# Convolution tables made beside the last experts, their sums in the mixer's stage, and two thresholds on ScalarE for the first eight experts

## The diff under test

The steps of the convolution's tables leave the first search. One piece or one octet is now made beside each of the experts 33 to 44: Pool takes its steps between its gather and its scatter, and ScalarE its exponential behind the expert's activations. The sums over the states (the taps) and the addition of D are now made on PE in the mixer's stage, with 16 pairs of matmuls into two banks, copied by ScalarE; the store of the taps follows there, and the first write of `h3` waits for it, since the taps are kept in `h3`'s place. The turns of the exponentials by token (PE and ScalarE) move from between the cuts to behind the last one. In the search of group 0 ScalarE counts two thresholds and VectorE one; all other groups keep two on VectorE. Group 1's turn of the slots and its sums of exponentials move on PE from before the first expert to between its hidden matmuls.

```diff
 
 CONV_CH = 8
 CONV_Q = D // 4 // CONV_CH
-CONV_PARTS = 5 + 2 * (CONV_Q + 3) + 1
+CONV_FROM = EX - 3 - 4 - CONV_Q
 CUTS = 2 * LEVELS
 HOT = 8
...
+        def on_act(g):
+
+            return 2 if g == 0 else 1
...
+        def conv_part(e):
+
+            part = e - CONV_FROM
+            if 0 <= part < 4:
+                return "into", part
+            if 4 <= part < 4 + CONV_Q:
+                return "octet", part - 4
+            return None, None
 
...
+            for two in range(2):
+                for key in range(2):
+                    low = (0.5 * 4.0 ** LEVELS + 0.5, 0.5)[key]
+                    for j in range(3):
+                        by_act = j >= 2 - two
+                        m = pool.memset(first_cuts[:, two, key, j:j + 1], (low - (j + 1) * top) if by_act else (j + 1) * top - low)
...
+            def conv_steps(e):
+                kind, q = conv_part(e - 1)
                 if kind == "into":
                     if q == 0:
                         pool.wait_ge(ld_conv, 16 * 14)
@@ -1262,24 +1263,23 @@
                         pool.tensor_tensor(b4[:, :], b4[:, :], c4[:, :], ALU.mult).then_inc(step.sem, 1)
                         pool.wait_ge(step.sem, step.up())
                         pool.tensor_scalar(minus_b4[:, :], b4[:, :], -1.0, None, ALU.mult).then_inc(step.sem, 1)
-                        bc = step.up()
+                        pool.wait_ge(step.sem, step.up())
                     piece = into[:, 4 * q:4 * q + 4, :]
                     pool.wait_ge(into_exp, q + 1)
                     pool.tensor_scalar(piece, piece, back_sign[:, 0:1], None, ALU.mult)
-                elif half == 0 and q < CONV_Q:
+                elif kind == "octet":
+                    chs = chs_of(q)
+                    pw = outof[:, chs, :]
+                    pool.wait_ge(powers, q + 1)
+                    pool.tensor_scalar(tile_power[:, chs], pw[:, :, 0], 1.0, None, ALU.mult).then_inc(step.sem, 1)
+                    pool.wait_ge(step.sem, step.up())
+                    pool.tensor_tensor(pw[:, :, 0::2], pw[:, :, 0::2], view(b4[:, chs], [1, CH], [0, P // 2 + 1]), ALU.mult)
+                    pool.tensor_tensor(pw[:, :, 1::2], pw[:, :, 1::2], view(minus_b4[:, chs], [1, CH], [0, P // 2]), ALU.mult)
+                kind, q = conv_part(e)
+                if kind == "octet":
                     chs = chs_of(q)
                     pool.tensor_tensor(outof[:, chs, :], view(a4[:, chs], [1, CH], [0, P + 1]),
                                        view(steps[:, :], [0, CH], [1, P + 1]), ALU.mult).then_inc(exponents, 1)
-                elif half == 1 and 1 <= q < CONV_Q + 1:
...
                     fetch(e + 3)
+                conv_steps(e)
                 if e >= 2:
                     scatter(e - 2)
...
-                if 3 <= n < 3 + NGROUP:
-                    turn_exp(n - 3)
-                for part in conv_parts(n):
-                    conv_steps(part)
             sum_rows(0)
+            for g in range(3):
+                turn_exp(g)
             turn_slots(0)
+            for g in range(3, NGROUP):
+                turn_exp(g)
             for piece in range(PIECES):
                 compact(0, piece)
-                if piece < len(CONV_REST):
-                    conv_steps(CONV_REST[piece])
             sum_exp(0)
             sum_rows(1)
-            turn_slots(1)
-            sum_exp(1)
             turn(0)
             for e in range(EX + 2):
                 if e + 1 < EX:
@@ -1491,6 +1471,10 @@
                 if e < EX:
                     for j in range(SK):
                         hidden(e, j)
+                        if e == 0 and j == 1:
+                            turn_slots(1)
+                        if e == 0 and j == 5:
+                            sum_exp(1)
...
+            def conv_steps(e):
+                kind, q = conv_part(e)
                 if kind == "into":
                     if q == 0:
                         act.wait_ge(ld_conv, 16 * 14)
                         act.wait_ge(conv_made, 1)
                     piece = into[:, 4 * q:4 * q + 4, :]
                     act.activation(piece, piece, ACT.Exp, scale=back[:, 0:1]).then_inc(into_exp, 1)
-                elif half == 0 and q >= 3:
-                    act.wait_ge(states_summed, q - 2)
-                    for i in range(2):
-                        at = (q - 3) * CH + 4 * i
-                        m = act.activation(taps[:, at:at + 4, :], ps[(OUT, BACK)[i]][0:4, :].rearrange("g (m l) -> g m l", m=4), ACT.Copy)
-                    m.then_inc(taps_copied, 1)
-                elif half == 1 and q < CONV_Q:
+                elif kind == "octet":
                     chs = chs_of(q)
                     act.wait_ge(exponents, q + 1)
                     act.activation(outof[:, chs, :], outof[:, chs, :], ACT.Exp).then_inc(powers, 1)
 
             def count(g, n):
                 act.wait_ge(cut_ready, cut(g, n) + 1)
-                act.activation(junk_a[:, g % 2, :], (kh, k2)[n // LEVELS][:, g % 2, :], ACT.Sign, bias=cuts[:, g % 2, 2:3], scale=1.0,
-                               accum_out=counts[:, g % 2, 2:3]).then_inc(counted_a, 1)
+                for j in range(3 - on_act(g), 3):
+                    m = act.activation(junk_a[:, g % 2, j - 1, :], (kh, k2)[n // LEVELS][:, g % 2, :], ACT.Sign, bias=cuts[:, g % 2, j:j + 1],
+                                       scale=1.0, accum_out=counts[:, g % 2, j:j + 1])
+                m.then_inc(counted_a, 1)
...
-                elif e == 0:
-                    act.wait_ge(st_taps, 16)
...
-                if 4 <= n < 4 + NGROUP:
-                    by_token(n - 4)
-                for part in conv_parts(n):
-                    conv_steps(part)
-            for part in CONV_REST:
-                conv_steps(part)
+            for g in range(NGROUP):
+                by_token(g)
...
+                conv_steps(e)
...
-                for j in range(2):
+                for j in range(3 - on_act(g)):
...
+            def signs():
+                dve.wait_ge(conv_made, 1)
+                dve.tensor_scalar(odd[:, :], odd[:, :], 1, None, ALU.bitwise_and).then_inc(conv_signs, 1)
+                dve.wait_ge(conv_signs, 1)
+                dve.tensor_copy(back_sign[:, :], odd[:, :]).then_inc(conv_signs, 1)
+                dve.wait_ge(conv_signs, 2)
+                dve.tensor_scalar(back_sign[:, :], back_sign[:, :], -2.0, 1.0, ALU.mult, ALU.add).then_inc(conv_signs, 1)
...
-            exp_sums(1)
...
+                if e == 0:
+                    exp_sums(1)
...
+                if e == CONV_FROM:
+                    signs()
...
+            def pe_taps():
+
+                for n in range(2 * NQ):
+                    bank = ps[TAPS[n % 2]]
+                    if n >= 2:
+                        pe.wait_ge(taps_copied, n - 1)
+                    pe.matmul(bank[0:4, :], conv["quarter"][:, :], conv["outof"][:, 4 * n:4 * n + 4, 1:P + 1], start=True, stop=False,
+                              skip_group_check=True)
+                    pe.matmul(bank[0:4, P - 1::P], c.ident[0:4, 0:4], conv["d_by_quarter"][:, 4 * n:4 * n + 4], start=False, stop=True,
+                              skip_group_check=True).then_inc(taps_summed, 1)
+
+            def act_taps():
+                for n in range(2 * NQ):
+                    act.wait_ge(taps_summed, n + 1)
+                    act.activation(new_taps[:, 4 * n:4 * n + 4, :], ps[TAPS[n % 2]][0:4, :].rearrange("g (m l) -> g m l", m=4),
+                                   ACT.Copy).then_inc(taps_copied, 1)
+                act.wait_ge(taps_copied, 2 * NQ)
+                act.dma_start(kernel_dram.rearrange("(g m) n -> g m n", g=4)[:, :, 0:P], new_taps).then_inc(st_taps, 16)
...
+                    if g == 0:
+                        dve.wait_ge(st_taps, 16)
...
+            pe_taps()
+            act_taps()
...
+            sp.wait_ge(st_taps, 16)
```

More of the change, by code:

```diff
@@ L1100, in experts @@
         xg = sb("gathered", [P, NX, CT, ROW])
-        late = sb("late", [P, max(MC * P, 2 * SK * CAP + 3 * CT * D + 4 * KH * CAP)])
+        late = sb("late", [P, 2 * SK * CAP + 3 * CT * D + 4 * KH * CAP])
         hT = late[:, 0:2 * SK * CAP].rearrange("p (s i n) -> p s i n", s=2, i=SK)
@@ L1108, in experts @@
         xgT = late[:, at_xgT:at_xgT + 2 * KH * CAP].rearrange("p (s k n) -> p s k n", s=2, k=KH)
-        taps = late[0:4, 0:MC * P].rearrange("p (m l) -> p m l", m=MC)
         w_tok = xg[:, :, :, :].rearrange("p a b r -> p (a b r)")[:, 0:NT * EX].rearrange("p (n e) -> p n e", e=EX)
@@ L1128, in experts @@
         rows_of, rows_before = sb("rows_of_expert", [P, EG, CHUNKS]), sb("rows_before", [P, EG, CHUNKS])
-        level_step, level_move = sb("level_step", [P, LEVELS, 3]), sb("level_move", [P, LEVELS, 3])
-        first_cuts, wanted = sb("first_cuts", [P, 2, 3]), sb("wanted", [P, 3])
+        level_step, level_move = sb("level_step", [P, 2, LEVELS, 3]), sb("level_move", [P, 2, LEVELS, 3])
```

(49 more changed lines are left out.)

## The program it belongs to

```python
logits = xf @ Wr.T
vals, idx = jax.lax.top_k(logits.T, cap)      # cap = 256 of 8,192 tokens, 48 experts
w = jax.nn.softmax(vals, axis=-1)
xg = xf[idx]
h = jax.nn.gelu(jnp.einsum('ecd,esdm->ecsm', xg, W1) + b1[:, None], approximate=False)
y = jnp.einsum('ecsm,esmk->ecsk', h, W2) + b2[:, None]
out = jnp.zeros_like(xf).at[idx.reshape(-1)].add((y.reshape(E, cap, D) * w[..., None]).reshape(-1, D))
...
P = jnp.exp(t[:, None, None] * A_log[None, :, :])     # t = 0..L-1, 16 states, 256 channels
K = jnp.einsum('lsm,sm->lm', P, C.T * B) * sign[:, None]
y = causal_convolution(x, K) + x * D[None, None, :]
```

## The kernel as it stood

| What | Value |
|---|---|
| Time, median of 3 runs | 2133.74 us (2131.2 to 2146.32) |
| Time of the profiled execution, and its span | 2147.28 us, 2145.5 us |
| First and last count of the search of groups 0 and 1 | 1007.0 us, 1103.4 us |
| Slots, one-hots and index of group 0 on VectorE | 1106 to 1142.6 us |
| First transpose of the first expert's tokens | 1160.32 us |
| 1022 to 1064 us: PE, VectorE, ScalarE, Pool busy | 19.7, 34.4, 26.6, 28.8 us of 42 |
| 1064 to 1110 us: the same | 26.0, 42.3, 23.2, 16.8 us of 46 |
| 1500 to 1640 us (experts): the same | 139.7, 67.7, 55.2, 70.4 us of 140 |
| One late expert on PE: from first hidden matmul to the next expert's | 9.8 us (1680.24 to 1690.05) |
| Pool in such an expert: two scatters and two gathers | 1.6, 1.6, 1.0 and 1.0 us, 0.3 us before each |
| Loads of the biases: issued, time to landing | 1014.71 us, 7.8 us |
| Mixer's stage: first load, first write of `h3` | 1731.33 us, 1754.18 us |

### Its profile

One profiled execution on the slowest core, in us unless ns is written; L12 is line 12 of the kernel. 1 busy time (PEld: TensorE's weight loads), 2 busy tenths in 40 slices (PEclk: granted clock), 3 DMA queues, 4 the chain that ended last, 5 costly groups with the idle time before them and its releaser, 6 DMA issues. The chain is left out here.

```text
span 2145.5 us, 30966 instructions
## 1 busy us (share of the span) xinstructions
PE 1761.3 (82%) x11261; PEld 1336.6 (62%) x11261; DVE 1443.8 (67%) x3389; ACT 783.3 (37%) x1469; POOL 830.6 (39%) x840
## 2 busy tenths in 40 slices
PE   7888998799979996982455999999999900997998
PEld 4457776577657775761224777777888700885776
DVE  4554896678767875763788888879642248456774
ACT  1222443244314441431532444444433324114553
POOL 1310353225522452344622354444545467003554
PEclk8867998799979997985557999999999955997999
DMA  4010011101111010113321566565666560551111
GB/s 140 20 40 1 21 61 37 56 11 52 52 40 32 32 52 23 32 53 101 92 30 39 129 166 154 154 165 142 177 173 184 136 196 0 159 158 25 50 50 59
DMA packets 237634, 176.66 MB, mean 82 GB/s; under 512 B 81212, under 2 KB 231716, under 8 KB 237356
## 3 DMA queue, kind: packets, MB, share of 16 engines
q1 hardware_dynamic: 209228, 145.13, 23.1%
q0 software_dynamic: 18432, 27.54, 5.9%
q10 hardware_dynamic: 9824, 2.02, 0.5%
HBM read 133.39 MB, written 41.26 MB: 81 GB/s over the span
## 5 line engine op out<-in xcount | busy, mean ns | idle before, releaser
L1418 PE MATMUL ps<-late,w 128*128 128x256 f32 x1536 | 356.3, 383 | 0.0
L1418 PEld LDWEIGHTS ps<-late,w 128*128 128x128 f32 x1536 | 283.8, 191 | 34.5 <-issue 0.4
L1298 POOL DMA_INDIRECT acc<-late,token_index x96 | 165.6, 1725 | 282.8 <-DVE late L1753 251.2
L1589 ACT ACTIVATE late<-ps,b_columns 128x256 f32<-128x256 f32 x384 | 160.9, 470 | 178.7 <-PE ps L1418 178.7
L579 POOL TENSOR_TENSOR numerators<-numerators,eps_kv_sum 128x272 f32<-128x272 f32 x64 | 48.7, 762 | 430.5 <-DVE numerators L1011 429.9
L949 DVE TENSOR_REDUCE key_max<-ps 128x8 f32<-128x512 f32 x128 | 82.3, 684 | 93.4 <-PE ps L700 93.4
L1753 DVE TENSOR_SCALAR late<-ps,gathered,inverse_sums 128x256 f32<-128x256 f32 x96 | 47.6, 538 | 125.1 <-PE ps L1442 116.0
L766 PEld LDWEIGHTS ps<-kv_blocks,query_featuresT 128*128 128x128 f32 x1024 | 124.8, 199 | 1.0 <-issue 1.0
L766 PE MATMUL ps<-kv_blocks,query_featuresT 128*128 128x34 f32 x1024 | 125.2, 279 | 0.0
L2025 PE MATMUL ps<-h_by_channel,into 128*16 128x64 f32 x512 | 27.6, 233 | 112.1 <-DVE ps L2074 112.1
L1289 POOL DMA_INDIRECT gathered<-hrow,token_index x96 | 99.6, 1038 | 42.9 <-issue 28.9
(11 more groups left out here) (329 smaller groups left out, 4217.7 us busy)
## 6 DMA issues: line engine op xcount, KB each, us to landing
w<-in_L_ffn_W_dram SPq DMA_DIRECT2D x48, 1024.0 KB, 6.2
toeplitz_reversed<-kernel_dram SPq DMA_DIRECT2D x32, 512.0 KB, 3.8
w<-in_L_ffn_W_dram SPq DMA_DIRECT2D x48, 256.0 KB, 7.1
x_tiles<-in_L_attn_query_dram SPq DMA_DIRECT2D x16, 512.0 KB, 4.2
x_again<-in_L_attn_query_dram SPq DMA_DIRECT2D x16, 512.0 KB, 4.0
acc<-x_again SPq DMA_DIRECT2D x16, 512.0 KB, 3.0
hrow<-expert_in SPq DMA_DIRECT2D x16, 512.0 KB, 2.9
x_all<-acc SPq DMA_DIRECT2D x16, 512.0 KB, 8.4
```

The costliest lines, as they stand in the source:

```text
L1298: pool.indirect_dma_start(out=acc, out_offset=bass.IndirectOffsetOnAxis(idx[:, e // EG % 2, e % EG, t:t + 1], 0), in_=y[:, e % 3, t, :], i ...
L1418: m = pe.matmul(ps[HID[n % 3]][:, j % 2 * CAP:(j % 2 + 1) * CAP], w1[:, e % NW, j // 2 * KH + k, j % 2 * P:j % 2 * P + P], xgT[:, e % 2, k ...
L1589: m = act.activation(hT[:, e % 2, i, :], ps[HID[(4 * e + n) % 3]][:, i % 2 * CAP:(i % 2 + 1) * CAP], ACT.Gelu, bias=b1T[:, e * SK + i:e * ...
```

## On the chip

Faster: a run takes 1.0% less time than it did.

The changed kernel takes 2115.28 us (median of 4 runs, 2109.6 to 2117.8), the kernel before 2138.48 us (median of 4 runs, 2131.2 to 2146.32): a ratio of 0.990, with a 95% interval of 0.9869 to 0.9931. That is 23.2 us faster.

A forecast was written before the change was run, and what follows sets the result against it. The prediction took the uncovered threshold search of groups 0 and 1, with VectorE as its floor, to bound that stretch. Search 32 plus first expert 3, minus last experts 3 and mixer 2, gave 30 us less: 2104 us, between 2090 and 2119.

The forecast's parts named there:

- The search: Threshold search of expert groups 0 and 1: without the convolution's tables it ends near 1073 instead of 1105, 32 us less.
- The floor: VectorE in the search: about 2.0 us per cut, 32 cuts some 64 us, switches and copies 8; changed pair 3.4 us.
- The late biases: In the search, turns of the biases, issued behind the same loads, hold PE in the third round until about 1022.6.
- the reason given for the old length: The old search took 98 us because of the tables: ScalarE sat 7.05 us behind a Pool table, counts queued behind.
- The start of the experts: First expert no longer waits for group 1's slots and sums: about 3 us less.
- The last experts: Beside the last experts, Pool has about 10.7 us of work in 9.8 us; lag reaching PE costs 3 us in all.
- The mixer: In the mixer, 16 PE steps of 0.95 us and more, then the store, end some 2 us late.
- The way to the other side: ScalarE holds PE 3 us in each of 12 experts, the store holds the mixer 10 us: 2136 us; slower chance 0.03.

## Review

### Why the prediction held, and where its steps were off

The kernel went from 2138.5 to 2115.3 us (ratio 0.990, 0.9869 to 0.9931), where 2104 us within 2090 to 2119 was forecast. The gain over the kernel before was forecast as 30 us and measured as 23.2. Of the 11.3 us by which 2104 was missed, 6.8 are the gain, and 4.7 the starting point: the kernel before had a median of 2133.7 us in the three runs that the forecast began from and of 2138.5 in four. That the range held is in part luck, since the search gave 4 us more than forecast and the start of the experts went the other way by 12.

**The main cause** is that the convolution's tables (with the turns of the exponentials beside them) left the search of the first two groups' thresholds, a stretch that nothing else covers. The search fell from 99.0 to 62.9 us. With the tables gone and both thresholds left on VectorE it took 72.3 us, and the whole kernel 2126.0 us beside 2137.0 for the one before (ratio 0.9949, 0.9923 to 0.9976). With the threshold moved alone and the tables kept, the search took 92.1 us and the kernel no measurable time less (0.9981, 0.9947 to 1.0016).

**The search, forecast as 32 us less, measured 36.1.** The floor was right: a pair of cuts, one of each group, was put at 3.4 us and takes 3.46. Without the second threshold on ScalarE the pair takes 4.12 and the search 72.3 us, where the prediction's floor for that case was 64 and 8; so the threshold's 0.67 us for each of 16 cuts is real (9.4 us of search in all). The late biases, which were to hold PE until 15.6 us behind the first count, held it until 15.7; from there to the end it took 47.2 us and not 50.4.

But the reason given for the old length was only a small part of it. The prediction saw ScalarE's counts queue behind its waits for Pool. One such wait, of 7.05 us on ScalarE, cost VectorE 2.53 us of idle time. VectorE's longest wait, 7.05 us as well, came from ScalarE's wait for the load of its first table. Together they make nearly all of the 9.9 us of idle time in the 26.7 that the tables cost. The other 16.8 us are VectorE's own instructions, which were longer beside Pool's tables: the step that moves the three thresholds took 530 ns on average and takes 158, their update 382 and takes 223. These small steps lie in the chain of each cut, between one count and the next. A step that began while Pool made a product for an octet ended with Pool's instruction, 1.52 us long in one place. The profile before showed it already: the mean of a three-element step stood at 530 ns, and the fastest of its kind at 156.

This fits the Trainium skill, GPSIMD Engine Reference, section 1 (Specifications), which says that Pool's ways into SBUF are shared with VectorE, and that VectorE's instructions contend there if they have two SBUF inputs or run in a 2-port perf mode. Both stretched steps have two SBUF inputs, while the counts, with one input tensor, kept 744 ns, and the comparison of sums that come from PSUM kept 160. Two SBUF inputs are not the whole of it here: a copy of three numbers took 0.90 us beside a Pool product (0.17 elsewhere), and a comparison of 512 with one input tensor 1.11 (0.35). Whether these ran in such a mode no trace shows.

**The start of the experts, forecast as 3 us less, measured 8.8 more.** This step failed. The prediction said that the first expert would no longer wait for group 1's slots and sums, and reckoned only with PE's wait for its own search step. It left out that the moved transposes of the slots now stand in PE's order behind the first experts' gathers. VectorE had the slots at 1104.9 us and waited 7.49 us for their turn, because PE had first waited for two gathers (4.28 and 1.81 us) and done eight matmuls; the mean granted clock of the stretch was 0.63. Then PE waited 6.82 us for VectorE's counts, which follow on those slots, and VectorE 4.77 us for the sums of exponentials behind twelve more matmuls. The third expert came 7.1 us later after group 1's choice than before, and the experts that follow took 1.7 us more. With these transposes and sums put back ahead of the first expert both stretches went back (29.4 and 381.0 us, against 30.1 and 381.0 in the kernel before), and the kernel took 2103.8 us beside 2137.0 of the kernel before (ratio 0.9848).

**The last experts, forecast as 3 us more, measured 4.5.** The mechanism was right. Pool's round of two gathers, two scatters and one octet was put at 10.7 us and is 10.6, in an expert of 9.8; the lag reaches PE through ScalarE, which waits 2.72 us for Pool's product. With that product made by VectorE (1.22 us there, 1.92 on Pool) the experts went back to 9.8 us and the kernel took 2106.1 us, although ScalarE still loaded two tables for each octet. So the table loads cost no time on the whole. The Trainium skill, ScalarE: Activation LUTs, section "What ACT_TABLE_LOAD costs", puts a change of table at about 1283 ns and another 1380 ns to drain. The load agrees, 1.28 us; the drain is not to be seen: the load begins 0.02 us after the activation before it has ended, and the next activation begins 1.29 us after the start of the load.

**The mixer, forecast as 2 us more, measured 1.8.** The first write of the normalised tokens (`h3`) came 5.4 us later in its stage than before: VectorE waits 3.07 us for the store of the taps, as forecast in kind, and 2.72 us for ScalarE, which begins to normalise 3.0 us after its factors are ready (0.04 us before the change), since it first copies the taps and issues their store; the prediction did not name this second wait. The writes behind it were 3.6 us quicker, since VectorE's waits for Pool among them fell from 11.1 to 7.7 us. So the net figure agrees although its parts were not foreseen. No experiment took this apart.

**The sum:** -36.1 and -1.0 in the search and the choice for group 0, +8.8 at the start of the experts, +4.5 at their end, +1.8 in the mixer and -1.2 behind it make -23.2 us. The way to the other side that was named, ScalarE holding PE for 3 us in each of 12 experts and the store holding the mixer for 10, did not happen: it was 0.8 us in each of the last few experts, and 3.07 us for the store. Its price was also added up wrongly: 36 and 10 us lost against 35 gained give some 2145 us, and not 2136.

### What to carry to other kernels

In a stretch where nothing overlaps, look at the mean of the smallest steps of its chain and not only at the waits: a three-element step at 530 ns beside others of its kind at 156 says that another engine's work is felt, and moving that work out can be worth more than the waits show (16.8 us of longer steps here, 9.9 of waits). Moving a hand-over between engines into a later loop "to overlap it" changes what stands in front of it in program order; list for each side what it will wait for first, or the two engines wait for each other in turn. Work put beside a full engine is free only up to the round of the engine that gets it: count that round (10.6 us against 9.8) before placing it.

### What the runs showed of the hardware

The attention stage was the same program in all six traces, and yet the search behind it began between 991 and 1014 us, a spread of 22 us. The time that PE was granted the lower of its two clocks (1.2 GHz) up to there, by the clock records of the traces, was 232.1, 235.5, 238.9, 256.0, 259.4 and 273.1 us, in the same order as the starts of the search: 991.4, 993.4, 995.0, 1006.7, 1007.0 and 1013.6 us. Two profiles can so differ by more than the change that is studied; the stages have to be compared from a common instruction on. Why the clock fell more often in some of the runs is not shown.

VectorE's steps on three numbers took up to 1.52 and 1.57 us while Pool multiplied tensors of 128x1032 or half that, against 0.16 and 0.22 us alone, and ended within 0.03 us of the end of a Pool instruction. The length of such a step was set there by what was left of Pool's, and not by its own size; beside Pool's multiplications of 128x1024 by one factor for each partition, three steps took 0.68 to 0.93 us and did not end so. Counts of 512 elements with one input tensor took 744 ns beside the same Pool instructions and without them.
